# Separate load semaphores at the start of an attention and six-layer kernel, and the first x transposes ahead of the weights'

## What was changed

Each quarter of x gets a semaphore of its own, and so do the identity and the first weights (`win`); the second weights, the bias and the mask stay on the old one. TensorE transposes x's first group first, then the first weights, then computes mean and variance of that group, and transposes the second weights after all groups of x. ScalarE's copies and VectorE's casts are put in the matching order.

```diff
-        x_loaded, w_loaded, const_loaded = sem("x_loaded"), sem("w_loaded"), sem("p_const_loaded")
+        x_loaded = [sem(f"x_loaded{g}") for g in range(4)]
+        ident_loaded, win_loaded, w_loaded, const_loaded = (sem(n) for n in ("ident_loaded", "win_loaded", "w_loaded", "p_const_loaded"))
...
             def _(sp):
                 for h in range(4):
-                    sp.dma_start(xin[:, 4 * h:4 * h + 4, :], x_rows[:, 4 * h:4 * h + 4, :]).then_inc(x_loaded, 16)
+                    sp.dma_start(xin[:, 4 * h:4 * h + 4, :], x_rows[:, 4 * h:4 * h + 4, :]).then_inc(x_loaded[h], 16)
...
             def _(act):
-                act.dma_start(c.ident[:], c.ident_dram).then_inc(w_loaded, 16)
-                act.dma_start(win[:], wqkv.rearrange("(a p) m -> p a m", p=P)).then_inc(w_loaded, 16)
+                act.dma_start(c.ident[:], c.ident_dram).then_inc(ident_loaded, 16)
+                act.dma_start(win[:], wqkv.rearrange("(a p) m -> p a m", p=P)).then_inc(win_loaded, 16)
                 act.dma_start(c.mask32[:], c.mask_dram).then_inc(w_loaded, 16)
...
-                act.wait_ge(wT_filled, 1)
-                nc.scalar.activation(wT[:].rearrange("p (c d h) -> p c d h", c=3, d=D1),
-                                     score_ps[:, 0, 0:QKV].rearrange("p (h c d) -> p c d h", h=H1, c=3), ACT.Copy).then_inc(wT_ready, 1)
-                act.wait_ge(wT_filled, 2)
-                nc.scalar.activation(wpT[:], score_ps[:, 1, 0:P], ACT.Copy).then_inc(wT_ready, 1)
                 for g in range(NG):
                     act.wait_ge(filled["xT"], g + 1)
                     nc.scalar.activation(c.x0[:, cols(g)], unit("xT", g), ACT.Copy).then_inc(drained[slot("xT", g)], 1)
                     if g == 0:
+                        act.wait_ge(wT_filled, 1)
+                        nc.scalar.activation(wT[:].rearrange("p (c d h) -> p c d h", c=3, d=D1),
+                                             score_ps[:, 0, 0:QKV].rearrange("p (h c d) -> p c d h", h=H1, c=3), ACT.Copy).then_inc(wT_ready, 1)
                         act.wait_ge(cleared, 3)
                         square(0, 0)
                         deviation(0, 0)
+                act.wait_ge(wT_filled, 2)
+                nc.scalar.activation(wpT[:], score_ps[:, 1, 0:P], ACT.Copy).then_inc(wT_ready, 1)
...
-                dve.wait_ge(w_loaded, 80)
+                centre(0, 0)
+                dve.wait_ge(ident_loaded, 16)
+                dve.wait_ge(w_loaded, 48)
                 nc.vector.tensor_copy(c.identb[:], c.ident[:]).then_inc(cast_ready, 1)
                 nc.vector.tensor_copy(c.mask[:], c.mask32[:]).then_inc(cast_ready, 1)
-                centre(0, 0)
...
-                pe.wait_ge(w_loaded, 80)
-                for j in range(3):
-                    m = nc.tensor.transpose(score_ps[:, 0, j * P:(j + 1) * P], win[:, j, :], c.ident[:])
-                m.then_inc(wT_filled, 1)
-                nc.tensor.transpose(score_ps[:, 1, 0:P], wp_in[:], c.ident[:]).then_inc(wT_filled, 1)
-                pe.wait_ge(cleared, 3)
+                pe.wait_ge(ident_loaded, 16)
                 for g in range(NG):
-                    pe.wait_ge(x_loaded, 64)
+                    pe.wait_ge(x_loaded[g], 16)
                     free("xT", g)
                     for j in range(TPG):
                         m = nc.tensor.transpose(unit("xT", g)[:, j * P:(j + 1) * P], xin[:, g * TPG + j, :], c.ident[:])
                     m.then_inc(filled["xT"], 1)
                     if g == 0:
+                        pe.wait_ge(win_loaded, 16)
+                        for j in range(3):
+                            m = nc.tensor.transpose(score_ps[:, 0, j * P:(j + 1) * P], win[:, j, :], c.ident[:])
+                        m.then_inc(wT_filled, 1)
+                        pe.wait_ge(cleared, 3)
                         mean(0, 0)
                         variance(0, 0)
+                pe.wait_ge(w_loaded, 48)
+                nc.tensor.transpose(score_ps[:, 1, 0:P], wp_in[:], c.ident[:]).then_inc(wT_filled, 1)
                 pe.wait_ge(wT_ready, 2)
```

## What the kernel has to compute

```python
def reference(x, ...):                       # x: (2, 1024, 128) f32
    x = x + _layernorm(_L0_attn_ref(_layernorm(x), Wqkv, Wproj, bproj))
    x = x + _layernorm(_L0_ffn_ref(_layernorm(x), ...))
    return x

def _L0_attn_ref(x, Wqkv, Wproj, bproj):     # 16 heads of 8; softmax over heads, per token
    qkv = jnp.einsum('bnm,fm->bnf', x, Wqkv).reshape(b, n, 16, -1)
    q, k, v = (qkv[..., :8], qkv[..., 8:16], qkv[..., 16:])
    attn = jax.nn.softmax(jnp.einsum('bnhd,bngd->bnhg', q, k) / 8.0, axis=-1)
    out = jnp.einsum('bnhg,bngd->bnhd', attn, v).reshape(b, n, -1)
    return jnp.einsum('bni,mi->bnm', out, Wproj) + bproj

def _L0_ffn_ref(x, ...):                     # 6 layers: local attention (window 32), gated FFN
    for i in range(6):
        x = attn_layer(shift_tokens(x), Wqkv[i], q_scale[i], k_scale[i], Wo[i]) + x
        x = ffn_layer(shift_tokens(x), ln_g[i], ln_b[i], W1[i], b1[i], W2[i], b2[i]) + x
    return x
```

## Where the time went without the edit

| what | value |
|---|---|
| time, median of 3 runs | 1810.22 us (1807.38 to 1822.75) |
| profiled execution, its own time | 1820.82 us |
| its span | 1819.0 us |
| mean granted TensorE clock | 0.970 |
| TensorE busy | 1689.6 us, 93% |
| VectorE busy | 1381.8 us, 76% |
| GpSimd busy | 1135.6 us, 62% |
| ScalarE busy | 1038.0 us, 57% |

### Profiler output for the unedited kernel

The page is one execution under the profiler, slowest core; times in us unless marked ns, Lnnn a source line. Parts: engine busy times, 40 slices in busy tenths (PEclk is TensorE's granted clock), DMA queues, the critical chain, the costliest instruction groups (busy, mean ns, idle before and its releaser), DMA issues. The chain is left out here.

```text
span 1819.0 us, 67475 instructions
## 1 busy us (share of the span) xinstructions
PE 1689.6 (93%) x30124; PEld 1048.6 (58%) x30124; DVE 1381.8 (76%) x1486; ACT 1038.0 (57%) x1357; POOL 1135.6 (62%) x578
## 2 busy tenths in 40 slices
PE   6775899999999998999999999999999999999986
PEld 4552465656665665566656565666656666665652
DVE  3872898887887878678878778788877887877832
ACT  2222565566566566566557556656756665765543
POOL 4772887666666666567666667666675665666611
PEclk9995899999999999999999999999999999999989
DMA  5000121122222113222213221213221222221210
GB/s 150 1 1 0 36 73 49 43 54 57 83 66 55 47 45 91 60 55 55 55 40 92 65 64 52 58 37 91 66 63 40 55 55 55 66 66 37 54 37 23
DMA packets 75892, 99.55 MB, mean 55 GB/s; under 512 B 22486, under 2 KB 35540, under 8 KB 75476
## 3 DMA queue, kind: packets, MB, share of 16 engines
q1 hardware_dynamic: 74916, 94.91, 19.1%
q10 hardware_dynamic: 688, 0.33, 0.1%
HBM read 18.64 MB, written 1.05 MB: 11 GB/s over the span
## 5 line engine op out<-in xcount | busy, mean ns | idle before, releaser
L679 POOL TENSOR_TENSOR rot<-rot 128x1024 f32<-128x1024 f32 x192 | 454.1, 2371 | 265.8 <-DVE rot L834 265.7
L685 POOL TENSOR_TENSOR rot<-rot,rsqrt 128x1024 f32<-128x1024 f32 x192 | 363.8, 1916 | 263.2 <-ACT rsqrt L730 263.2
L952 PE MATMUL ring<-w_qkv,xsA 128*128 128x512 f32 x768 | 374.1, 611 | 4.5 <-PEq L154 4.5
L721 ACT ACTIVATE squares<-ring 128x1024 f32<-128x1024 f32 x192 | 197.2, 1028 | 223.1 <-PE ring L952 222.9
L831 DVE TENSOR_TENSOR rot<-ring,rope_layer 128x1024 f32<-128x1024 f32 x192 | 234.8, 1223 | 67.5 <-ACT squares L721 54.9
L834 DVE TENSOR_TENSOR rot<-ring,rope_layer 128x1024 f32<-128x1024 f32 x192 | 233.3, 1215 | 0.0
L966 PEld LDWEIGHTS ring<-ident,rot 128*128 128x128 f32 x1536 | 177.2, 143 | 82.9 <-issue 67.4
L966 PE MATMUL ring<-ident,rot 128*128 128x128 f32 x1536 | 207.9, 279 | 15.4 <-DVE l_prob L854 7.9
L999 PEld LDWEIGHTS ring<-pT,v_win 64*64 64x64 f32 x9216 | 194.8, 138 | 47.1 <-issue 47.1
L842 DVE TENSOR_REDUCE ss<-squares 128x16 f32<-128x1024 f32 x192 | 220.4, 1190 | 0.2 <-issue 0.2
L999 PE MATMUL ring<-pT,v_win 64*64 64x32 f32 x9216 | 207.0, 223 | 14.6 <-issue 14.6
(11 more groups left out here) (122 smaller groups left out, 2422.3 us busy)
## 6 DMA issues: line engine op xcount, KB each, us to landing
v_win<-v_tok SPq DMA_DIRECT2D x384, 128.0 KB
v_win<-v_tok SPq DMA_DIRECT2D x384, 64.0 KB
w_qkv<-in_L_ffn_Wqkv SPq DMA_DIRECT2D x18, 512.0 KB, 6.4
w_o<-in_L_ffn_Wo SPq DMA_DIRECT2D x24, 128.0 KB, 3.4
w<-in_L_ffn_W SPq DMA_DIRECT2D x6, 341.0 KB
xin<-in_L_attn_x SPq DMA_DIRECT2D x4, 256.0 KB, 4.6
rope<-in_rope SPq DMA_DIRECT2D x1, 1024.0 KB, 6.6
out<-e_rows SPq DMA_DIRECT2D x4, 256.0 KB, 2.3
```

The lines of the kernel that those rows point to most:

```text
L679: nc.gpsimd.tensor_tensor(rot[:, x, n % 2, :], rot[:, x, n % 2, :], rot2[:, x, :], ALU.add).then_inc(rot_ready[x], 1)
L685: nc.gpsimd.tensor_tensor(hv, hv, yv[:, x * HEADS:(x + 1) * HEADS, None].broadcast_to([P, HEADS, DH]), ALU.mult).then_inc(unit_ready[x], 1)
L721: nc.scalar.activation(sqr[:, x, :], unit("qk"[x], n), ACT.Square).then_inc(sq_ready[x], 1)
L952: m = nc.tensor.matmul(ps[:, h * GT:(h + 1) * GT], c.xsA[:, tile_col(n):tile_col(n) + P], wt.qkv[:, layer % 2, f:f + GT], start=True, stop ...
```

## Measured

About level: a run takes 0.4% less time than it did.

The changed kernel took 1809.99 us (median of 22 runs, 1804.76 to 1819.2), the kernel before 1817.18 us beside it (22 runs, 1807.38 to 1829.46). The ratio is 0.996, with a 95% interval of 0.9947 to 0.9973: 7.2 us faster, between 4.9 and 9.6. The change is a gain of 0.4%, clear of noise and far under 1%. Executions of one kernel spread over as much as 22 us, so one profiled execution beside another says little about the end of the span, and much about its first 20 us, which repeat to within 0.1 us wherever the same matmuls run at the same speed.

A forecast was written before the change was run, and what follows sets the result against it. It took the first microseconds as bound by a serial chain that waited for the bias: 4.9 us earlier less 0.4 us for win's transposes, so 4.5 us off, giving 1806 us, 8 times in 10 between 1799 and 1814.

The forecast's parts named there:

- Main cause: First microseconds of the span: a serial chain from x transposed to first projection binds; starting it earlier moves the end 4.5 us.
- What freed the start: TensorE's first instruction, at 8.09 us, waited for the small bias bp, last of five loads counted on one semaphore.
- The transposes were forecast near 4.1 us: x's first transposes need only the identity and x's first quarter, there at 3.9 us: start near 4.1, not 9.0.
- The three transposes of the first weights: Between x's transposes and the mean: they take 0.9 us, mostly under the copy to x0 and its wait; charged 0.4 us.
- The sum of 4.5 us: At the start of xn: 4.9 us earlier transposes less 0.4 us for win's transposes gives 4.5 us.
- The step that missed: Transpose of wp and the casts wait for bp as before, but have slack until the first projection; no cost charged.
- The 4.5 us should arrive whole at the end: Remaining 1,800 us: layer stages follow the attention by data, not loads, so all 4.5 us, 0.25%, reach the end.
- The clock as a way to lose: TensorE's mean clock grant 0.01 lower adds some 17 us to 1,690 us of work, giving 1823 us; slower by over 1%: 0.03.
- The forecast of 1806 us: Whole kernel: 1806 us, 8 times in 10 between 1799 and 1814; chance 0.94 of landing within 1%.

## Afterwards

### Why the prediction was right, and where its terms were off

**Main cause, right.** The prediction said that the kernel's first 18 us are one serial chain (transpose x, mean, variance, scaled xn, first projection), that a late small load held its start, and that the end of the kernel would follow that start. That is what was measured: the kernel got faster because its first transposes of x no longer wait for loads that they don't read. With the change the first x transpose moved from 9.00 to 4.14 us and xn from 17.95 to 13.16 us. The kernel became faster by 0.4% (ratio 0.996, 0.9947 to 0.9973) in one comparison and by 0.24% (0.9976, 0.9959 to 0.9993) in another. With ten more clears ahead of TensorE's first instruction, so that xn came 13.37 us later than in the kernel before, the changed kernel took 12.9 us longer than it (8.7 to 17.0). So a delay at the head of this kernel isn't hidden further on, and it arrives at the end one for one within that interval, which is 0.65 to 1.27 us for each us. This rests on six times: in the one profile of that kernel the layers began 16.5 to 17.7 us later than in the kernel before, and what followed took 1624.4 us, less than in any other profile, so the delay wasn't carried evenly from stage to stage.

**What freed the start, right, and now divided.** TensorE's first instruction waited on a semaphore shared by five loads, and the last to land was the bias bp, 0.5 KB that no early instruction reads. The prediction named only this load. The second weights wp (issued at 2.88 us, landing 4.7 us later) were there only near 7.6 us, and by an estimate from the issues and landings of x (the fourth quarter issued at 2.3 us, up to 5.3 us to landing) so was the last quarter of x, on whose joint semaphore the first transposes of x waited too. By these numbers the bias alone accounts for about 0.5 us, and the rest needed a semaphore for each quarter of x and wp behind x as well. No run kept x on one semaphore with the weights apart, so how much the four semaphores of x give by themselves is not shown. A shared count can't tell which of its loads has landed, so every reader waits for the latest one. The Trainium skill, DMA: Bandwidth & Descriptors, "Why a DMA increments its semaphore by 16 and not by 1", says that only the full count means that the data has landed, and advises one semaphore for each slot in flight. No run here reads at a lower count; what the traces show is the price of one count for several loads, a wait until 8.09 us on bp in the kernel before, against 4.14 us on x in the change.

Semaphores alone did little: with the new semaphores and the old order, TensorE started at 5.56 us, stood at the transpose of the second weights until the bias landed at 8.22 us, and xn came at 17.43 us, 0.52 us early; the ratio was 0.9996 (0.9975 to 1.0017). The new order with the joint wait brought xn to 16.59 us, 1.36 us early, and only 0.31 us of that is seen at the start of the mean (0.80 us, counted from the end of the wait, which came 0.49 us later in that execution); the rest came nearly all from variance matmuls that ran at higher speed (1.13 us and not 2.08 us for the pair), which the change itself didn't have (2.07 us). With the new semaphores, the first weights `win` ahead of x and only the second weights put behind it, xn came at 14.72 us: 3.23 us of the 4.79 us. TensorE took its matmuls in order in all of these traces, so the separate semaphore pays only if nothing that waits for a later load stands ahead of the reader.

**Sizes.** The transposes were forecast near 4.1 us, 4.9 us early, from the fastest landing among x's four loads; they started at 4.14 us, 4.86 us early. The three transposes of the first weights, charged at 0.4 us, cost 0.11 us: the mean was 4.75 us early. The sum of 4.5 us stood against 4.79 us at xn and 4.67 us at the first projection.

**The step that missed.** The prediction gave the transpose of the second weights, moved behind x, slack until the first projection. It has none: ScalarE copies its result behind the copies of x's other three groups, and the projection, which doesn't read it, waits for both weights. xn was ready at 14.43 us and the projection started at 14.69 us, released by that copy; in the second profile of the change it started at 15.08 us, 0.67 us after xn was ready. In the kernel before it started 0.14 us after xn was ready, so this took 0.1 to 0.5 us of the gain.

**"The 4.5 us should arrive whole at the end", not settled to the microsecond.** At the start of the layers the head start was on average 4.1 us (182.7 and 181.5 us before, 178.9 and 177.1 us with the change). The behaviour that blurs it is the granted clock: between 160 and 180 us it was 0.50 in the kernel before and in the change alike, and in the layers the same stretch was granted 0.83 in one execution and 1.00 in the next. The Trainium skill, TensorE: Matmul & The Clock Gate, "Part 1: The HAM clock gate", has only two rates, half and full (1.2 and 2.4 GHz), with the half rate as the default that activity releases; the trace agrees, with 0.50 between 160 and 180 us, where TensorE had 10 matmuls in the kernel before, and 1.00 between 1000 and 1500 us, where it had 9,444. Without any change, the stretch from the first layer projection to the end took 1636.3 us in one profile of the kernel before and 1628.5 us in the next. So of the 12.4 us between the first two profiled spans, 3.8 us were the head start and 8.6 us came in the layers, where a repeat of either kernel moves by 5 to 8 us. In the first comparison the time moved by 7.2 us (4.9 to 9.6), in the second by 4.4 us (1.3 to 7.4). The second fits the head start; the first is 2.4 us over the 4.8 us at xn, and its lower end, 4.9 us, lies just above them. Nothing in the traces gives that remainder a cause in the change: the layers took 1632.5 us in its second profile, more than the 1628.5 us of the kernel before. Nor do the other kernels show one: over all eight profiles that stretch took 1624.4 to 1636.3 us, and both 1635.7 and 1624.4 us belong to kernels with the new order. Whether some of the remainder is real stays open.

**The clock as a way to lose, not seen.** The prediction's way to a slower kernel was a mean clock lower by 0.01. It was 0.970 and 0.976 in the two profiles of the kernel before, and 0.975 and 0.974 in those of the change. The 9.0 us between the first two spans, 1819.0 and 1810.0 us, go with 0.006 of clock, which is 15 us for 0.01 and near the 17 us that the prediction reckoned with; but it is a difference between executions of one kernel.

**The absolute time.** The forecast of 1806 us was 4.2 us off the 1810.22 us that three runs of the kernel before had given. Over 22 runs the kernel before took 1817.18 us, and from there the same sum gives 1812.7 us; 1809.99 us was measured. A median of three runs with a spread of 15 us was 7.0 us low, more than the 4.5 us that were forecast, and the gain was 2.7 us larger than forecast. The two errors partly cancel, so it is in part luck that 1806 us lies only 4.0 us from the measured time. In two later comparisons, each on a chip of its own, the kernel before took 1812.62 us (29 runs) and 1816.63 us (23 runs), so an absolute time of three runs says little at this size.

### What to carry to other kernels

Give a load its own semaphore where its reader stands at the head of a serial chain, and in the same change move every instruction that waits for a later load behind that reader: here the semaphores alone brought xn 0.52 us forward, the order alone 1.36 us (0.95 us of it a faster pair of matmuls in that execution), and both together 4.79 us. Look at the second-last and third-last load too: with the bias alone out of the way, others would have held the start until about 7.6 us (an estimate). After such a move look at who releases the next join, as a weight that isn't needed yet can become its last member. For an effect of some microseconds in 1,800, read it where it arises in the trace, and repeat both kernels before taking a difference in the later part for an effect.

### What the runs showed of the hardware

- The same matmuls of the same kernel, 29,744 of them, kept TensorE busy for 1570.3 us in one execution and 1564.5 us in another, and their stretch took 1636.3 and 1628.5 us. Between 560 and 580 us the granted clock was 0.83 on average in the first, part of it at the lower level, and stayed at 1.00 in the second.
- The first matmuls of the kernel ran at half speed: two of 512 columns took 2.08 us at 10.75 us, and 1.02 us at 26.62 us. Whether the variance pair still ran slowly differed between two kernels whose first matmuls stood 0.5 us apart: 2.08 us for the pair at 14.33 us, 1.13 us for it at 13.93 us. The profile gives a granted clock of 1.00 for both (14 to 15 us), so here the speed is read from the durations of equal matmuls and not from that column.
- The start itself moves by the landing of small loads: TensorE's wait for the bias ended at 8.09 us in the kernel before and at 8.58 us in the kernel with the new order and the joint wait, where the bias took 4.6 and 5.0 us from issue to landing.
